# Attention's value products: two units in one run over four column groups, at every even unit

### What does this kernel compute?

```python
s    = q @ k.T + bias          # 128 queries x 176 keys, -BIG outside the window
p    = softmax(s)              # normalised before it is used
o    = p @ v                   # the value products that the change touches
x    = x + concat(o over heads) @ proj_w + proj_b
```

### Which lines change?

`values(v)` now does units v and v + 1 in one run, with the heads of both inside the loop over halves and key blocks, so that four matmuls that follow one another write four different column groups. It is called at every even unit from 2 on, for the two units before it, ahead of that unit's turns (before: at every unit, behind the turns), and for units 6 and 7 after the loop. The wait for the copy of image 0's attention result out of bank 7 moves with it from unit 5 to unit 6. The products and their order of accumulation stay the same.

```diff
             def values(v):
-                im, heads = pair(v)
+                units = (v, v + 1)
                 if v == 0:
                     pe.wait_ge(k_sb, 4)
                 for i in range(2):
-                    pe.wait_ge(pt_sb[i], v + 1)
+                    pe.wait_ge(pt_sb[i], v + 2)
                 for w in range(TPI):
                     for kb in range(2):
-                        for i, h in enumerate(heads):
-                            o, c = 32 * (h % 4), HALF * (h // 4) + P * w
-                            last = pe.matmul(ps[o:o + 32, 7, c:c + P], vz[:, 2 * (TPI * im + w) + kb, h],
-                                             pt[:, 2 * (v % 2) + i, (2 * w + kb) * P:(2 * w + kb + 1) * P],
-                                             start=(kb == 0), stop=(kb == 1), skip_group_check=True)
-                last.then_inc(pv, 1)
+                        for u in units:
+                            im, heads = pair(u)
+                            for i, h in enumerate(heads):
+                                o, c = 32 * (h % 4), HALF * (h // 4) + P * w
+                                last = pe.matmul(ps[o:o + 32, 7, c:c + P], vz[:, 2 * (TPI * im + w) + kb, h],
+                                                 pt[:, 2 * (u % 2) + i, (2 * w + kb) * P:(2 * w + kb + 1) * P],
+                                                 start=(kb == 0), stop=(kb == 1), skip_group_check=True)
+                last.then_inc(pv, 2)
...
                 if v == HEAD_PAIRS + 1:
                     pe.wait_ge(v_sb, 2)
+                if v == HEAD_PAIRS + 2:
+                    pe.wait_ge(at_sb, 1)
+                if v and v % 2 == 0:
+                    values(v - 2)
                 probs_turn(v)
-                if v == HEAD_PAIRS + 1:
-                    pe.wait_ge(at_sb, 1)
-                if v:
-                    values(v - 1)
-            values(IMAGES * HEAD_PAIRS - 1)
+            values(IMAGES * HEAD_PAIRS - 2)
             turn(3, 0)
```

### What did one profiled run look like?

How to read it: one execution, slowest core, us unless ns; L and a number is a source line. 1 busy time by engine, 2 the same in 40 slices (tenths; PEclk the granted TensorE clock), 3 DMA queues, 4 the chain that set the end, 5 groups by cost and what they waited for, 6 DMA issues and landing times.

```text
span 300.7 us, 4937 instructions
## 1 busy us (share of the span) xinstructions
PE 274.3 (91%) x1742; PEld 136.8 (46%) x1742; DVE 227.5 (76%) x624; ACT 154.1 (51%) x337; POOL 121.6 (40%) x79
## 2 busy tenths in 40 slices
PE   7999999999999997989999999999989979699792
PEld 2433222222223441255556878555556545456461
DVE  3328999999999999867759765466854475796955
ACT  2156665556356443817665885857313655234250
POOL 4002999999999977533002454000110000102002
PEclk9999999999999999999999999999969999999998
DMA  5894000000000000050000000000000000000000
GB/s 159 286 378 175 0 0 1 2 1 0 2 1 0 2 0 0 2 209 1 2 0 1 3 2 0 2 1 2 0 0 2 1 3 0 0 2 0 10 2 9
DMA packets 5290, 9.50 MB, mean 32 GB/s; under 512 B 2721, under 2 KB 3425, under 8 KB 5010
## 3 DMA queue, kind: packets, MB, share of 16 engines
q1 hardware_dynamic: 5266, 9.19, 8.8%
HBM read 9.06 MB, written 0.13 MB: 31 GB/s over the span
## 4 chain that ended last, share of the span: by engine, by line
PE 52%; DVE 31%; issue 9%; ACT 4%; POOL 3%; DMA 1%; DVEq 0%; POOLq 0%
DVE arena L1355 12%; PE ps L912 6%; PE ps L897 6%; DVE arena L1342 4%; DVE x L1470 4%; PE ps L786 3%; PE ps L1162 3%; PE ps L712 3%; PE ps L828 2%; PE ps L1065 2%; PE ps L834 2%; PE ps L1050 2%; PE ps L927 2%; PE ps L675 2%; PE ps L1132 2%
## 5 line engine op out<-in xcount | busy, mean ns | idle before, releaser
L430 POOL TENSOR_TENSOR arena<-arena 128x1024 f32<-128x1024 f32 x31 | 72.5, 2355 | 13.2 <-DVE arena L1355 13.1
L1355 DVE TENSOR_TENSOR_SCAN arena<-ps,arena 128x1024 f32<-128x1024 f32 x32 | 72.5, 2281 | 0.4 <-ACT ps L518 0.4
L518 ACT ACTIVATE ps<-ps,aneg 128x510 f32<-128x510 f32 x64 | 39.5, 656 | 28.6 <-PE ps L786 28.4
L396 POOL TENSOR_TENSOR rstd<-ve,mhalf 128x2 f32<-128x2 f32 (+1 forms) x14 | 10.6, 755 | 107.5 <-DVE ve L1265 99.7
L786 PE MATMUL ps<-arena 32*128 32x510 f32 x128 | 36.5, 635 | 3.5 <-DVE arena L1342 2.8
L544 ACT ACTIVATE arena<-ps,cols 128x256 f32<-128x256 f32 x64 | 25.5, 473 | 14.3 <-PE ps L899 13.7
L1342 DVE TENSOR_TENSOR arena<-ps,arena 128x1024 f32<-128x1024 f32 x26 | 31.1, 1201 | 0.7 <-PE ps L792 0.7
L792 PE MATMUL ps<-arena 32*128 32x512 f32 x104 | 29.1, 635 | 0.0
L834 PE MATMUL ps<-idle 128*128 128x512 bf16 x93 | 25.3, 382 | 0.0
L1470 DVE SCALAR_TENSOR_TENSOR x<-ps,ww,x 128x64 f32<-128x64 f32 x86 | 17.9, 277 | 7.6 <-PE ps L927 7.5
L1162 PE MATMUL ps<-xt,arena 64*128 64x256 f32 x64 | 16.8, 394 | 3.8 <-DVE arena L1677 3.8
(11 more groups left out here) (198 smaller groups left out, 535.6 us busy)
## 6 DMA issues: line engine op xcount, KB each, us to landing
arena<-in_w SPq DMA_DIRECT2D x5, 512.0 KB, 5.4
bias<-in_rpb SPq DMA_DIRECT2D x1, 1408.0 KB, 8.6
w<-in_w SPq DMA_DIRECT2D x2, 512.0 KB, 6.3
arena<-in_w SPq DMA_DIRECT2D x1, 1024.0 KB, 11.0
arena<-in_w_conv SPq DMA_DIRECT2D x1, 576.0 KB, 3.6
w_bc<-in_w_bc SPq DMA_DIRECT2D x1, 512.0 KB, 6.5
c<-in_c SPq DMA_DIRECT2D x1, 336.0 KB, 5.7
arena<-in_spread SPq DMA_DIRECT2D x1, 256.0 KB, 6.6
```

What stands on the lines that cost most here:

```text
L430: pool.tensor_tensor(hc[:, i % HC_SLOTS], states[i % STATE_SLOTS], c_all, ALU.mult).then_inc(hc_done, 1)
L518: act.activation(a, a, ACT.Exp, scale=aneg[:, q:q + 1]).then_inc(exp_done, 1)
L1355: dve.tensor_tensor_scan(h, decay_banks(i).rearrange("p s l -> p (s l)"), h, 0.0, ALU.mult, ALU.add).then_inc(scan_done, 1)
```

### How long did it take before?

| what | before |
|---|---|
| time, median of 3 runs | 301.25 us (299.77 to 302.66) |
| the profiled execution | 302.46 us, span 300.7 us |
| TensorE matmuls, busy | 274.3 us (91%) |
| VectorE, busy | 227.5 us (76%) |
| ScalarE, busy | 154.1 us (51%) |
| GpSimd, busy | 121.6 us (40%) |
| turns (L1050), start of first to last | 165.8 to 185.8 us |
| value products (L1065), start of first to last | 169.3 to 187.7 us |

### What was expected?

TensorE seemed to set the pace, with ScalarE's chain and another through VectorE and GpSimd close behind. Of 3.4 us less TensorE work about 1 us reaches the end: 301.25 - 1.0 = 300.3 us, range 298.6 to 302.3.

### Faster or slower?

New time over old: 0.9922, so faster.

| | before | after |
|---|---|---|
| time, median of 20 runs each | 302.64 us | 299.83 us |
| ratio after / before | | 0.9922, 95% interval 0.9897 to 0.9947 |
| the profiled execution, span | 300.7 us | 299.9 us |
| its mean granted TensorE clock | 0.985 | 0.984 |
| TensorE matmuls, busy | 274.3 us | 271.7 us |

A forecast was written before the change was run, and what follows sets the result against it.

The forecast's parts named there:

- Four column groups halve a value run: Value runs in the attention stage: eight of 1.00 us become four of 1.15 us, 3.4 us less work on TensorE.
- Only part of it reaches the end, because ScalarE's chain takes over: Attention stage, even units: the turn follows the double run, ScalarE's copy and exponentials start hardly earlier; last turn about 1 us sooner.
- The end of the stage is a draw: After the last turn: about 0.8 us waiting for a copy plus a 1.15 us run stand where 1.94 us stood.
- The way to the slower side, weight loading or issue setting 62 ns a matmul: Value runs: a double run stays 2.0 us, last copies are exposed, 301.25 + 0.9 = 302.2 us; no separate chance given.
- The sum took the clock as given: Whole kernel: the closing sum, 301.25 - 1.0 = 300.3 us, with no term for TensorE's clock.

### Why was the prediction right, and what it left out?

The prediction was 300.3 us, 1.0 us less than 301.25 us, within 298.6 to 302.3 us, and most likely within 1%. The direction, the range and the mechanism in the stage held; the gain came out at more than twice the forecast, because one term was missing. That 300.3 us lies so close to the measured 299.83 us is in part luck: the 301.25 us it started from was the median of three executions, that of twenty is 302.64 us, and a start 1.4 us too low made up for a gain that was too small.

The main cause of the gain is that four column groups work side by side: a run of two units takes 1.08 us where it took 1.94 us, and this shortens the attention stage by 1.21 us. The rest, 0.6 to 1.2 us, goes with less time at TensorE's lower clock later in the program.

- **Four column groups halve a value run: right, and slightly too cautious.** The prediction took 1.15 us for a run of two units, between a floor of 0.87 us from one stream of 128 columns and 1.94 us from two groups. All four runs take 1.08 us, and within the stage TensorE is busy for 3.42 us less, where 3.4 us was forecast. With the units done one behind the other in the same place, the double run took 1.54 us and the kernel was 0.6 us slower than the one before at an equal clock (300.29 against 299.67 us). So the groups side by side are the cause of what the stage gained, not the place of the run. The Trainium skill, on its page TensorEngine Tiling (Array Packing), section Theoretical Speedup, gives a small dimension of at most 32 a tiling factor of 4 and up to four times the speed. The trace agrees as far as it goes: from two groups to four it was 1.94 to 1.08 us, a factor of 1.8.
- **Only part of it reaches the end, because ScalarE's chain takes over: right.** The prediction let 1.0 us of 3.4 us through, since at even units the turn and ScalarE's copy behind it now wait for the double run. The last turn starts 1.23 us sooner, and ScalarE's exponentials are now the first entry of the chain, at 25.7%.
- **The end of the stage is a draw: right.** The prediction put 0.8 us of waiting for VectorE's copy and a run of 1.15 us against 1.94 us. It is 0.87 us and 1.08 us.
- **The way to the slower side, weight loading or issue setting 62 ns a matmul: wrong.** In the changed kernel 32 matmuls take 1.08 us, 34 ns each.
- **The sum took the clock as given: the step that failed.** It went from 301.25 us by 1.0 us to 300.3 us, as if all else stayed. The stage gave 1.21 us, but the gain was 2.4 us in the first comparison and 1.8 us when it was repeated. At an equal mean clock the two kernels are 1.10, 1.14 and 1.17 us apart in three groups of executions; the rest is that the common group moved, from 0.984 to 0.988 (34 of 58 executions) to 0.989 to 0.995 (18 of 32). Of the executions that were profiled, those at 0.984 to 0.987 spent 6.8 us at 1.2 GHz between 10 and 290 us, and one at 0.990 spent 3.4 us. Six filler matmuls (1.3 us), behind the attention or behind the second involution, brought the changed kernel to 302.4 us, all of the way back, though at an equal clock they cost 1.0 to 1.1 us. So half to two thirds of the measured gain is the shorter stage, and the rest is fewer or shorter stretches at 1.2 GHz later on.

What decides where TensorE's clock falls is open. The page TensorE: Matmul & The Clock Gate of the Trainium skill, Part 1, says that the window over which activity is judged runs free and does not start anew with the kernel, which is why the point of a switch varies. The executions of the kernel before agree with that: one and the same program falls into groups from 299.67 us at a clock of 0.997 to 304.16 us at 0.976. Two places of a fall are seen in the traces behind the stage, at about 220 us (the second involution) and at about 261 us (where the last normed rows are turned). Fillers between the two had the same effect as fillers ahead of both, so the time at which the first is reached can't be all of it; whether the delay counts or the fillers' own work was not told apart. Which of the two falls the usual execution of the changed kernel is spared isn't shown, since no trace was taken of one at 0.992. The nearest, at 0.990 and with the fillers behind the attention, fell once, at 222 us, and not at 261 us. The counts behind the fillers are small (11 and 12 executions).

### What carries over to other kernels?

Where small matmuls write 32 partitions each, put as many different column groups as there are next to one another in program order, even if it means doing two units late together; then look for which engine's copies the longer run now holds up, because here that kept two thirds of what TensorE saved (3.42 us less work, 1.21 us less time). Before a change of under 1% is believed in its size, compare executions of equal mean clock: a shift of about a microsecond can be worth as much again, or be taken back, by where the clock falls afterwards.

### What did the runs show of the hardware that was not expected?

- Two value runs that follow one another in two column groups each took 1.94 us in the kernel before, where a wait and a semaphore stand between them, and 1.54 us without these: with nothing in between, matmuls behind the seam ran beside those ahead of it in other column groups (18 and 19 records under way in the middle quarters of the run, 8 in the outer ones). That the wait is what kept them apart before was argued, not tried by itself.
- Six filler matmuls of 0.216 us each, 1.3 us, cost 2.5 us in the median of all runs, although at an equal clock they cost 1.0 to 1.1 us.
